# Reordering the second part's tiles, moving six of eight final normalisations into the tile loop, and giving the up weights twelve places

## What was changed

Planning of the second part now makes two lists of eight experts each. The first list holds every tile in which rows of the first three batches are left (at most up to tile `THIRD` = 55), the second the tiles that hold rows of the last batch alone. From tile 62 on (`THIRD + 7`), six of the eight halves are loaded (by SyncE), reduced (VectorE), given their factors (GpSimd, two halves at a time) and, four of them, scaled and stored (ScalarE) between tiles; two more are scaled after the last tile's ReLU, and the last two halves go as before. Up weights get twelve places (eight of them in buffers that attention has left) and are loaded eight tiles ahead. The hardware loops over tiles 24 to 67 are unrolled. Planning has a few more and wider steps.

```diff
-W1_SLOTS = 4
-R_SLOTS = 4
-LOOP_START, LOOP_END = 24, (MOE_TILES - 2) // W1_SLOTS * W1_SLOTS
+THIRD = SECOND + ((B - 1) * S * TOPK - SECOND * P + E * (P - 1)) // P
+R_SLOTS, W1_SLOTS, W1_AHEAD = 4, 12, 8
+LOADS_AT = {THIRD + 7: (0, 1), THIRD + 8: (2, 3), THIRD + 9: (4, 5)}
+STATS_AT = {THIRD + 7: 0, THIRD + 8: 1, THIRD + 10: 2, THIRD + 11: 3, THIRD + 13: 4, THIRD + 14: 5}
+RSTDS_AT = {THIRD + 9: 0, THIRD + 12: 1, THIRD + 15: 2}
+OUT_AT = {THIRD + 10: 0, THIRD + 11: 1, THIRD + 13: 2, THIRD + 14: 3}
...
+        w1_homes = [w1_sb[:, i] for i in range(4)]
+        w1_homes += [home[:, 0].rearrange(order)[:, i * DT * HID:(i + 1) * DT * HID]
+                     for home, order in ((v_aug, "p t h d -> p (t h d)"), (z, "p t d -> p (t d)")) for i in range(2)]
+        w1_homes += [heads[:, i, k] for i in range(2) for k in range(2)]
...
+                for n in range(4, MOE_TILES):
...
+                    if W1_SLOTS <= n + W1_AHEAD < MOE_TILES:
+                        load_up(n + W1_AHEAD, (n + W1_AHEAD) % W1_SLOTS)
...
+                    if n in LOADS_AT:
+                        for slot in range(2):
+                            sp.wait_ge(s_yst[slot], 16 * ((THIRD + 1 - slot) // 2))
+                        for i in LOADS_AT[n]:
+                            half_in(i)
...
+                def half_out(i):
+                    act.wait_ge(s_rs, min(i // 2, B - 1) + 1 + (i == HALVES - 1))
+                    for t in range(HALF):
+                        nc.scalar.activation(total[:, i, t, :], total[:, i, t, :], ACT.Identity,
+                                             bias=shift[:, i, t, :], scale=frs[:, i, t, :]).then_inc(s_o, 1)
+                    if i < HALVES - 2:
+                        act.wait_ge(s_o, HALF * (i + 1))
+                        act.nop(nofuse=True)
+                        act.dma_start(out_halves[i], total[:, i]).then_inc(s_ost, 16)
...
+                def rstds_of(lo, hi):
+
+                    pool.wait_ge(s_st, hi * HALF)
...
                 def turn(n):
                     add_rows(n - 1, (n - 1) % R_SLOTS)
                     m = n - SCATTERS_FROM
                     if 0 <= m < 2 * TILES:
                         scatter(B - 1, m, m // TILES)
+                    if n in RSTDS_AT:
+                        rstds_of(2 * RSTDS_AT[n], 2 * RSTDS_AT[n] + 2)
```

More of the change, by code:

```diff
@@ L172 @@
 TAIL += [step for k in range(PLAN_STAGES) for step in (("tile", 12 + k), ("plan", k))]
-TAIL += [("tile", n) for n in range(12 + PLAN_STAGES, LOOP_START)]
+TAIL += [("tile", n) for n in range(12 + PLAN_STAGES, TAIL_TILES)]
 TAIL_ACC = (("at", 2), ("wo", 2), ("x1t", 0), ("lg", 0), ("x1t", 2), ("lg", 2), ("lg", 3))
@@ L377, in layer @@
         thr = piece(NT * (E + 3) + E * NTHR, NTHR)
-        n_tiles, ends, starts, row_shift, done = (piece(NT * (E + 3) + (E + 1) * NTHR + i * E, E) for i in range(5))
-        zero_rows = piece(NT * (E + 3) + (E + 1) * NTHR + 5 * E, ROW)
+        n_tiles, ends, starts, row_shift, done = (piece(NT * (E + 3) + (E + 1) * NTHR + i * 2 * E, 2 * E) for i in range(5))
+        zero_rows = piece(NT * (E + 3) + (E + 1) * NTHR + 11 * E, ROW)
+        ceils = piece(NT * (E + 3) + (E + 1) * NTHR + 10 * E, E)
         stats = sb("stats", [P, TILES, 6], where=A)
@@ L513, in _ @@
                 load_rows(1, 1, True)
-                for n in range(1, W1_SLOTS):
+                for n in range(1, 4):
                     load_up(n, n, True)
@@ L517, in _, with half_in @@
                     load_rows(n, n, True)
-                for n in range(4, SP_LOOP):
+                sp.wait_ge(s_pv, (B - 1) * NU // 2)
+                for n in (4, 5):
+                    load_up(n, n, True)
+                sp.wait_ge(s_x1st, 16 * (B - 1))
+                for n in (6, 7):
+                    load_up(n, n, True)
+                sp.wait_ge(s_qk, B * NU)
+                for n in range(8, W1_SLOTS):
+                    load_up(n, n, True)
+                def half_in(i):
+                    sp.dma_start(total[:, i], in_halves[i]).then_inc(s_in[i], 16)
+                for n in range(4, MOE_TILES):
+                    if n + W1_AHEAD == SECOND:
+                        sp.wait_ge(tables_ready, 2)
                     if n == SECOND:
-                        second_part()
+                        sp.wait_ge(tails_zero, 16 * E)
+                        sp.wait_ge(s_spare, 16)
+                        sp.wait_ge(s_scat, 256 * B)
                     load_rows(n, n % R_SLOTS)
-                    load_up(n, n % W1_SLOTS)
                     if n == 10:
@@ L532, in _ @@
                         sp.dma_start(xs_d[bass.ds(row, P), :], zero_rows).then_inc(tails_zero, 16)
[L533 to L539, removed]
+                    if n in LOADS_AT:
[3 more added lines that the diff above has]
+                            half_in(i)
                 for slot in range(2):
                     sp.wait_ge(s_yst[slot], 16 * ((MOE_TILES + 1 - slot) // 2))
-                for i in range(HALVES):
-                    sp.dma_start(total[:, i], in_halves[i]).then_inc(s_in[i], 16)
-                for i in range(HALVES):
+                for i in range(HALVES - 2, HALVES):
+                    half_in(i)
+                for i in range(HALVES - 2, HALVES):
                     sp.wait_ge(s_o, HALF * (i + 1))
@@ L761, in _, with rows_t @@
                     body(b, b > 0, b < B - 1)
-                def rows_t(n, held, loads, first=False):
-                    slot = held % 2
-                    pe.wait_ge(s_xs[held], 16 * loads)
+                def rows_t(n, first=False):
+                    slot, held = n % 2, n % R_SLOTS
+                    pe.wait_ge(s_xs[held], 16 * (n // R_SLOTS + 1))
                     if not first:
@@ L770, in rows_t, with up @@
                     mm.then_inc(s_xsT_ps, 1)
-                def up(n, slot, held, loads, first=False):
+                def up(n, first=False):
+                    slot, held = n % 2, n % W1_SLOTS
                     pe.wait_ge(s_xsT, n + 1)
-                    pe.wait_ge(s_w1[held], 16 * loads)
+                    pe.wait_ge(s_w1[held], 16 * (n // W1_SLOTS + 1))
                     if not first:
@@ L780, in up, with down @@
                             mm = nc.tensor.matmul(ps_h[slot][:, f * P:(f + 1) * P],
-                                                  w1_sb[:, held, dt, f * P:(f + 1) * P], xs_t[:, slot, dt, :],
+                                                  w1_t[held][:, dt, f * P:(f + 1) * P], xs_t[:, slot, dt, :],
                                                   start=dt == 0, stop=dt == DT - 1)
                     mm.then_inc(s_h_ps, 1)
-                def down(n, slot, first=False):
+                def down(n, first=False):
+                    slot = n % 2
                     e = pe.value_load(table[0:1, EXPERT, bass.ds(n, 1)], min_val=0, max_val=E - 1)
@@ L793, in down, with turn @@
                     mm.then_inc(s_y_ps, 1)
[L795 to L803, removed]
+                def turn(n):
+                    if n + 1 < MOE_TILES:
+                        rows_t(n + 1, n < 1)
+                    if n < MOE_TILES:
+                        up(n, n < 2)
+                    if n >= 1:
+                        down(n - 1, n < 3)
                 last = {key: value for key, value in last.items() if key < 0}
@@ L812, in _ @@
                             pe.wait_ge(s_exp, B * NU)
-                            rows_t(0, 0, 1, True)
-                        turn(n, n, n // W1_SLOTS + 1)
+                            rows_t(0, True)
+                        turn(n)
                     elif kind in JOBS:
                         job(kind, n, B - 1, TAIL)
[L817 to L821, removed]
+                for n in range(TAIL_TILES, MOE_TILES + 1):
+                    turn(n)
             @block.scalar
@@ L934, in relu_out, with turn @@
                     out.then_inc(s_hT, 1)
[L936 to L941, removed]
+                def half_out(i):
[7 more added lines that the diff above has]
+                        act.dma_start(out_halves[i], total[:, i]).then_inc(s_ost, 16)
+                def turn(n):
+                    if n + 1 < MOE_TILES:
+                        rows_out(n + 1, (n + 1) % 2, n < 1)
+                    relu_out(n, n % 2, n < 2)
+                    if n in OUT_AT:
+                        half_out(OUT_AT[n])
                 for kind, n in TAIL:
@@ L953, in _ @@
                             act.wait_ge(s_bias, 1)
[L954 to L965, removed]
+                        turn(n)
+                for n in range(TAIL_TILES, MOE_TILES):
+                    turn(n)
+                for i in range(len(OUT_AT), HALVES):
+                    half_out(i)
             @block.vector
@@ L1169, in plan_stage @@
                     n, first, counts = hi - lo, max(lo, 1), load[:, 0, :]
-                    by_size, by_expert = [P, E, NTHR], [P, n, E]
+                    lists = 2 if second else 1
```

(128 more changed lines are left out.)

49 lines of the change are left out of this document (24 added, 25 removed).

## The program it belongs to

```
x = layernorm(x + attention(x))                      # x: (4, 1024, 256)
probs = softmax(x @ Wg); topk_p, topk_i = top_k(probs, 2)
for e in range(8):                                   # rows of tokens that chose e
    y = (relu(xs @ W1[e] + b1[e]) @ W2[e] + b2[e]) * p
    out[token] += y
x = layernorm(x + out)
```

## The kernel as it stood

| what | value |
|---|---|
| time, median of three | 834.38 us |
| profiled execution, its own time | 834.98 us |
| its span | 833.2 us |
| PE busy | 755.8 us (91%) |
| DVE, ACT, POOL busy | 477.5, 466.1, 320.4 us |
| chain that ended last | PE 72%, DVE 9%, ACT 6%, issue 4%, DMA 4%, POOL 3% |

### One profiled run, no edit

How to read it: one execution, slowest core, us unless ns; L and a number is a source line. 1 busy time by engine, 2 the same in 40 slices (tenths; PEclk the granted TensorE clock), 3 DMA queues, 4 the chain that set the end, 5 groups by cost and what they waited for, 6 DMA issues and landing times.

```text
span 833.2 us, 19778 instructions
## 1 busy us (share of the span) xinstructions
PE 755.8 (91%) x5787; PEld 434.4 (52%) x5788; DVE 477.5 (57%) x1466; ACT 466.1 (56%) x882; POOL 320.4 (38%) x445
## 2 busy tenths in 40 slices
PE   6888999999999999999999789999999999999930
PEld 3322333433333433333432224988999999999920
DVE  1565565687765687765687885356543333332334
ACT  2577758558658658658657675433343434434317
POOL 2131131141546141546141474234655443344435
PEclk9899999999999999999999999999999999999975
DMA  8000900001003001003001114577999888888758
GB/s 214 1 2 18 334 4 2 1 25 54 33 20 129 1 17 62 33 21 103 1 9 45 40 40 168 136 210 169 258 264 259 224 217 205 216 201 220 164 133 299
DMA packets 75293, 94.74 MB, mean 114 GB/s; under 512 B 9712, under 2 KB 54608, under 8 KB 75088
## 3 DMA queue, kind: packets, MB, share of 16 engines
q1 hardware_dynamic: 60528, 74.82, 29.0%
q0 software_dynamic: 13296, 17.83, 11.6%
q10 hardware_dynamic: 1392, 1.12, 0.5%
HBM read 66.34 MB, written 27.41 MB: 113 GB/s over the span
## 4 chain that ended last, share of the span: by engine, by line
PE 72%; DVE 9%; ACT 6%; issue 4%; DMA 4%; POOL 3%; SPq 1%; DVEq 0%; ACTq 0%; POOLq 0%
PE scores L695 16%; PE scores L780 14%; PE scores L791 14%; PE acc L715 11%; ACT p_sb L831 4%; PE scores L629 3%; PE misc L646 3%; DVE p_sb L1120 2%; PE misc L623 2%; PE scores L768 2%; DMA x_scratch<-x_in,dest 2%; PE misc L634 2%; PE misc L603 1%; DVE fst L1325 1%; POOL expert_in_scratch L1361 1%
## 5 line engine op out<-in xcount | busy, mean ns | idle before, releaser
L831 ACT ACTIVATE p_sb<-scores 128x1024 f32<-128x1024 f32 (+3 forms) x384 | 295.2, 815 | 144.8 <-PE scores L695 144.7
L1120 DVE TENSOR_SCALAR p_sb<-p_sb 128x1024 f32<-128x1024 f32 (+3 forms) x384 | 226.9, 604 | 110.7 <-ACT p_sb L831 107.3
L1342 POOL TENSOR_SCALAR_AFFINE_SELECT p_sb<-p_sb 128x256 f32<-128x256 f32 x256 | 111.7, 449 | 318.0 <-DVE p_sb L1120 318.0
L695 PE MATMUL scores<-heads 32*128 32x512 f32 (+3 forms) x1536 | 179.4, 535 | 22.2 <-ACT p_sb L831 19.4
L1394 POOL DMA_INDIRECT x_scratch<-x_in,dest x71 | 110.2, 1552 | 150.4 <-DMA x_scratch<-x_in,dest 77.2
L932 ACT ACTIVATE x_t<-scores,b_t 128x128 f32<-128x128 f32 x284 | 81.2, 368 | 148.2 <-PE scores L780 139.4
L715 PE MATMUL acc<-p_sb,v_aug 128*17 128x512 f32 (+3 forms) x1536 | 161.0, 491 | 0.0
L780 PE MATMUL scores<-x_t,w_sb 128*128 128x128 f32 x1136 | 139.4, 276 | 0.4 <-ACT x_t L923 0.4
L791 PE MATMUL scores<-w_sb,x_t 128*128 x568 | 135.3, 381 | 0.2 <-ACT x_t L932 0.2
L780 PEld LDWEIGHTS scores<-x_t,w_sb 128*128 128x128 f32 x1136 | 133.3, 193 | 0.7 <-ACT x_t L923 0.6
L1273 DVE TENSOR_TENSOR x_t<-scores,b_sb 128x256 f32<-128x256 f32 x71 | 30.2, 425 | 153.3 <-PE scores L791 129.2
(11 more groups left out here) (168 smaller groups left out, 559.8 us busy)
## 6 DMA issues: line engine op xcount, KB each, us to landing
w_sb<-in_L_ffn_W_dram SPq DMA_DIRECT2D x79, 512.0 KB, 4.4
kr<-expert_in_scratch SPq DMA_DIRECT2D x36, 130.0 KB
latent<-expert_in_scratch SPq DMA_DIRECT2D x35, 130.0 KB, 3.2
x_in<-in_L_attn_x_dram SPq DMA_DIRECT2D x16, 256.0 KB, 4.5
z<-in_L_attn_x_dram SPq DMA_DIRECT2D x4, 1024.0 KB, 5.6
x_scratch<-z SPq DMA_DIRECT2D x4, 1024.0 KB, 4.5
p_sb<-x_scratch SPq DMA_DIRECT2D x8, 512.0 KB, 7.5
out_dram<-p_sb SPq DMA_DIRECT2D x8, 512.0 KB, 3.0
```

The lines of the kernel that those rows point to most:

```text
L695: mm = nc.tensor.matmul(scores[:, SCORES_AT[b, u + j // 2] % S_SLOTS, j % 2, o:CHUNK], heads[rows, g % 2, 1, kt * P:(kt + 1) * P], heads[r ...
L831: nc.scalar.activation(p_sb[:, u % P_SLOTS, :, o:CHUNK], scores[:, SCORES_AT[b, u] % S_SLOTS, :, o:CHUNK], ACT.Exp, scale=SCALE).then_inc( ...
L1120: nc.vector.tensor_scalar(pp, pp, EXP_LO, EXP_HI, ALU.max, ALU.min).then_inc(s_clip, 1)
L1342: nc.gpsimd.affine_select(out=pp, in_=pp, compare_op=ALU.is_ge, fill=0.0, base=0, pattern=[[0, 2], [1, P]], channel_multiplier=-1).then_in ...
```

## On the chip

Change in run time: +2.1%.

The changed kernel takes 850.71 us (median of four runs, 849.66 to 855.69); the kernel before took 835.26 us in the runs beside it. The ratio is 1.0209, with a 95% interval from 1.0179 to 1.0239: slower. The two medians differ by 15.5 us, and the interval stands for 15 to 20 us. The profiled execution took 849.66 us, its span is 847.8 us.

A forecast was written before the change was run, and what follows sets the result against it. TensorE was taken to set the expert part's pace, with the tail after the last add deciding the gain: 834.4 us less 12.8 us gives 821.6, with 0 to 3 us of stall, most likely none; predicted 821.5, between 816 and 827.

The forecast's parts named there:

- the tail: After the last add: two halves left instead of eight, so the end moves from 833.2 to 820.4 us, saving 12.8 us.
- ScalarE has over 2 us free per tile and takes a half in four of the last tiles: Between the last tiles: scaling a half costs ScalarE 2.4 us and should fit in its idle time.
- factors between adds: GpSimd's factor work: only about 1.9 us for the last half, after the last add, was counted.
- 0 to 3 us of stall, most likely none: First list's expert changes: adds fall some 2 us behind for each of eight tiles; four output places absorb most.
- this is not absorbed and ScalarE waits for late factors as well: Strongest way to a slower kernel: add lag of 8 x 2.2 us, 17 us, ending at about 838 us; slower had 0.03.
- places for weights and unrolled loops at no cost: Expert part: TensorE is busy all 40 us at full clock, so more weight places and unrolled loops buy nothing.

## Afterwards

### Why the prediction was wrong

The forecast was 821.5 us, between 816 and 827, with a chance of 0.95 for faster. The kernel takes 850.7 us, against 835.3 for the kernel before.

**Main cause.** Six of the eight final normalisations were put into queues that work in program order, behind GpSimd's chain of adds, and the new order of the tiles makes that chain run late. TensorE waits 19.1 us for ScalarE and for rows, and its last matmul ends at 822.3 instead of 798.3 us. The last add starts 25.5 us later (826.15 instead of 800.69 us), while the tail behind it is only 10.9 us shorter (21.6 instead of 32.5 us). Neither half of the change costs this much alone. With the new order but no overlapped work the kernel took 839.4 us, and with the overlapped work in the old order 841.8 us. In the old order with only the adds of tiles 41 to 48 forced one behind another it took 852.4 us, the time of the whole change.

**Right: the tail.** The prediction walked from the last sums through two halves instead of eight and forecast a saving of 12.8 us. The traces show 10.9 us. The difference is a slower last add and load, 5.29 and 4.55 us instead of 3.78 and 4.01. The prediction kept the start of this tail where it was, and that is what failed.

**Wrong: "ScalarE has over 2 us free per tile and takes a half in four of the last tiles".** A half is 512 output rows, and its factors are the scale and shift that GpSimd computes for it. The step compared busy times and did not ask when the factors are ready. ScalarE came to the first scaling at 784.9 us and waited until 795.8, with the copy and ReLU that TensorE needed behind it. TensorE waited 10.2, 2.4 and 2.1 us for ScalarE, and after the first of these waits ran about 4 us at half clock (1.2 instead of 2.4 GHz). The trace of before already held the warning: add 63, behind which the factors stand, started at 780.8 us, when ScalarE's ReLU of tile 65 was over at 777.8 (the adds carry the numbers of their tiles). GpSimd's timeline of the kernel before:

```profile
780.76 1.54 POOL L1394 DMA_INDIRECT x_scratch<-x_in,dest  x1 [1.37 <-DMA x_scratch<-x_in,dest]
```

With the scaling put after the last ReLU the kernel took 843.2 instead of 850.7 us, and in the old order 834.2 instead of 841.8: 7.5 and 7.6 us. The Trainium skill, in "PSUM — Partial Sum Buffer", section "Engine vs sequencer instructions", states that "ScalarE/VectorE/GpSimdE queues are strict FIFO". The trace agrees: the copy ran 0.6 us after the scaling ended, at 798.5 us, although TensorE had finished its input at 785.0 us.

**Wrong: factors between adds were left out of the sum.** The prediction counted 1.9 us of GpSimd for the last half alone. It missed the factors of three pairs, 3.3 us each plus the 1.2 us until the next add. They stand in the queue that issues the adds. With the scaling put last it took 28.6 us from add 63 to add 70 with the factors between them and 17.3 us without, 11.3 us on the path to the last add. In the whole change TensorE's waits hide this: the last add comes 3.9 us behind the last matmul. With the scaling last it comes 15.2 us behind. In the old order with the scaling last it came 11.7 us behind instead of 2.4, and these 9.3 us ate most of what the tail saved (834.2 us, no gain). Not all of the 9.3 us need be the factors': in that kernel add 63, ahead of all factors, was already late (791.0 us, against 780.7 with the places and unrolling alone), and the early loads of the six halves (223 instead of 81 GB/s from 760 to 780 us) put adds 57 and 58 each about 7 us behind the one before. How the 9.3 us divide stays open. The Trainium skill ("GPSIMD Engine Reference", section "Key points") names GpSimd as the only option for indirect DMAs. By the page it is the factors, not the adds, that could go to another engine; no run here tried either.

**Wrong: the lag of the adds as "0 to 3 us of stall, most likely none".** The prediction had the adds fall behind by some 2 us for each of eight tiles, and four output places absorb most of it. The lag was smaller, 11.9 us at add 48, and by the output places it was absorbed as foreseen: TensorE was busy without a break from 580 to 763 us. But the overlapped work waits for adds in two places. SyncE waits for add 54 before it loads the first halves, and the next rows stand behind these loads: TensorE stood still 4.4 us for rows, and then ran some 4 us at half clock. And the factors come behind the late adds: add 63 started at 791.5 instead of 780.8 us. The one sentence on the other side, "this is not absorbed and ScalarE waits for late factors as well", named this way and gave it about 838 us and 0.03.

**Wrong: places for weights and unrolled loops at no cost.** The prediction said that they "buy nothing" and had no term for what they take. The places, the early loads and the unrolled loops cost something: with only these the kernel took 836.9 us, 0.47% more (0.20 to 0.75%). The eight early loads raise the traffic of 520 to 540 us from 141 to 350 GB/s, and TensorE is busy 17.19 instead of 18.68 us in the next 20 us, with a granted clock of 0.91 instead of 1.00. Of its waits there one grew, for VectorE in the routing of the last batch, from 0.2 to 1.7 us. That the traffic does it is not shown; the unrolling wasn't tried by itself.

**The account.** In per cent of the time before: places, early loads of weights and unrolling 0.47, the order on top of them 0.27, the overlapped work on top of them 0.48, together 1.22. The whole change costs 2.09. By this account the other 0.87, about 7 us, exist only where late adds meet waits for them. These are differences of ratios whose intervals are each some 0.5 wide, so the split is rough; that the whole is more than its parts is borne out by five forced waits between the adds of tiles 41 to 48, which cost 10.5 us in a kernel with the overlapped work.

### What to carry to other kernels

Free time on an engine is not free time in its queue. Before work is threaded into a loop, find for each piece when its input is ready and what stands behind it in the same queue, and give it a place where its input is ready even if the producer is late. When the producer's queue is itself the chain that ends last (here the adds), put nothing more in it, and don't choose an order that makes its steps wait for each other. Compute the start of the last link, not the length of the tail alone.

### What the runs showed of the hardware

Two long waits of TensorE cost more than their length: after 4.4 and 10.2 us of idleness the granted clock was 0.50 and 0.53 over the next 4 us, in which one tile's `up` took 3.4 to 3.6 us instead of 1.8. In the changed kernel the indirect adds of 128 rows of 1 KB landed 3.8 to 8.4 us after their start. Neighbours that may overlap were issued as little as 1.85 us apart; at tiles 41 to 48, kept apart, they were 4.5 to 6.2 us apart, slower than TensorE's 3.7 us per tile. With six loads of 512 KB under way beside them two adds came 7.1 and 7.2 us behind the one before, where without the loads it was 2.5 and 4.4 us. On GpSimd, the power for a pair of halves (128x8) took 1.67 us and for one half (128x4) 1.04 us.
